# The FFN's output norm on VectorE in two passes instead of four, with beta added to X ahead of it on GpSimd

## The chip, the cores and the metric

The kernel runs on one core of a Trainium2 chip. The metric is the device time of one execution in microseconds; lower is better. A core has five engines that run their own instruction streams and meet only at semaphores: TensorE (PE in the profile, its weight loads PEld), VectorE (DVE), ScalarE (ACT), GpSimd (POOL), and SyncE (SP), which here only issues transfers.

## The reference

Two layers of cross attention and feed-forward network over 2048 tokens of width 512. What the change touches is the tail of the first layer's FFN:

```python
def _layernorm(x, gamma, beta):
    mu = jnp.mean(x, axis=-1, keepdims=True)
    var = jnp.var(x, axis=-1, keepdims=True)
    return (x - mu) * jax.lax.rsqrt(var + LN_EPS) * gamma + beta
h = jax.nn.relu(jnp.einsum('bsh,hi->bsi', hidden_states, up_w)) ** 2
shared_out = jnp.einsum('bsi,ih->bsh', h, down_w)
...
return _layernorm(shared_out + routed_out, ln_gamma, ln_beta)
...
x = x + _L0_xattn_ref(_layernorm(x, axis=-1), ctx_4096, ...)
x = x + _L0_ffn_ref(_layernorm(x, axis=-1), ...)
x = x + _L1_xattn_ref(_layernorm(x, axis=-1), ctx_4096, ...)
x = x + _L1_ffn_ref(_layernorm(x, axis=-1), ...)
```

So with y the FFN's output of a token, X becomes X + (y - mean) * r * gamma + beta, where r is the inverse root of the variance. Both gamma and beta are rows of 512 numbers.

## The kernel before

X (2048 x 512, float32) stays in SBUF all the time as 16 tiles of 128 tokens; a chunk is 4 tiles. Every large product is made of float16 matmuls on a high and a low half, three passes per product; ScalarE writes the high half of an operand, VectorE the low half.

The order of work on every engine is written out by hand, and every dependence is a counting semaphore. There are three long stretches:

1. **The first layer's attention**, from the start to about 1012 us, 8 head groups by 4 chunks.
2. **The first layer's FFN**, chunk by chunk, about 1012 to 1273 us. A chunk has 12 `job`s (numbers 0 to 11: UP, FC1 and EX products; after each, ScalarE and VectorE make the halves), then `ffn_down` and `ffn_fc2` for each of its 4 tiles. Behind those VectorE does four things per tile n: `y_of` (lines 1928 and 1930) gets y out of PSUM and counts `f_y`, `y_stats` takes mean and variance, ScalarE's `y_root` and VectorE's `newton` (lines 647 to 658) make r, and then `y_norm` and `y_add_to_x` finish the tile. y is in the buffer yn, one for all tiles but the last, whose y is in y_last (R in the profile).
3. **The second layer**, tile by tile. Its first tiles are started early: tile 0's attention is woven into chunks 2 and 3 (`ffn_last` is chunk 3), tile 1's into the end of chunk 3 and into `step_one`, which also begins the experts of tile 0. From `attn_step(2)` on, about 1304 us, the steps repeat.

`y_norm` and `y_add_to_x` of a tile stand at these places in VectorE's order: tiles 0, 1, 2 of each chunk in the chunk's tail (the stretch of `ffn_down` and `ffn_fc2`); the chunk's last tile in the next chunk, `y_stats` before job 1, `y_norm` before job 4, `y_add_to_x` before job 5 (for chunk 3: `y_norm` before job 4, `y_add_to_x` after it); tiles 14 and 15 in `step_one`. So in `step_one`:

```python
                less_max(n, 1)
                y_norm(NT - 2)
                y_add_to_x(NT - 2)
                mask_of(0)
                ...
                y_norm(NT - 1)
                y_add_to_x(NT - 1)
                norm_stats(dve, attn_stat(n + 2), 1, x_tile(n + 2), True)
```

`mask_of(0)` begins with a read of a PSUM bank (line 1986) that TensorE waits for before it reuses the bank (`pe.wait_ge(r_lg, n)` ahead of a transposition, line 716).

Other names: `chunk_xn` (line 697) and `tile_lo` (line 704) make the normed tiles of the next chunk in the tail of a chunk; `n_xn` counts the normed tiles, so a tile of X is no longer read for the FFN's input once `n_xn` has passed it. Line 1901 is the square of a job on VectorE, 1903 its low half, 1907 the low half of an FC1 or EX job; 1399 is ScalarE's relu of a job; 2071 the low half of the probabilities; 1501 ScalarE's copy of the turned probabilities; 2039 the copy that ends the keys' preparation, before SP's DMA transpose. GpSimd splits weights until about 1012 us (lines 516, 530, 567, 576), clears buffers (605 to 620), and from 1289 us on adds up experts (line 629). gamb and betb, gamma and beta copied to all partitions, lie in R5 (R in the profile).

Of the kernel before, what the change touches and what calls it, by code (L numbers as in the profile page):

```python
# [25 lines left out]
ALU = mybir.AluOpType  # L26
# [7 lines left out]
NT = NTOK // P  # L34
NC = 4
CH = NTOK // NC
TC = CH // P
# [33 lines left out]
def build(nc, x, ctxT, wB, wX, biasB, bo, gam, bet, lnw, be, bg, w_split, out):  # L71
    with ExitStack() as stack:
        def sb(name, cols, dt=F16):
            return stack.enter_context(nc.sbuf_tensor(name, [P, cols], dt))[:, :]

        def sem(name):
            return stack.enter_context(nc.semaphore(name))
# [5 lines left out]
        X = sb("X", NT * D, F32).rearrange("p (t d) -> p t d", t=NT)  # L83
# [14 lines left out]
        ystat = sb("ystat", 16, F32)  # L98
# [51 lines left out]
        gamb, betb = R5[:, 0:D], R5[:, D:2 * D]  # L150
# [85 lines left out]
        const_in, out_done = sem("const_in"), sem("out_done")  # L236
# [9 lines left out]
        n_xn, n_hi, n_lo, n_turned, n_stored = (sem("n_" + s) for s in "xn hi lo turned stored".split())  # L246
# [7 lines left out]

        u_mm, u_rel, u_sq, u_hi, u_lo = (sem("u_" + s) for s in "mm rel sq hi lo".split())
        g_mm, g_top, g_sum = sem("g_mm"), sem("g_top"), sem("g_sum")
        f_mm, f_rt, f_y, f_t, f_g, f_b, f_add = (sem("f_" + s) for s in "mm rt y t g b add".split())
        y_bn, y_mv, y_arg, y_ln, y_r0, y_a, y_a2, y_b, y_r = (sem("y_" + s) for s in "bn mv arg ln r0 a a2 b r".split())

        a_q, a_qhi, a_qlo, a_kv, a_kvhi, a_klo, a_kdup = (sem("a_" + s) for s in "q qhi qlo kv kvhi klo kdup".split())  # L260
# [11 lines left out]
        z0_ready = sem("z0_ready")  # L272
# [17 lines left out]
        def attn_stat(n):  # L290
            return n * 2 + 30 if not isinstance(n, int) or n > 1 else (28, 33)[n]
# [7 lines left out]
        def chunk_first(c):  # L299

            return c * TC + NT + TC + (1 if c == 2 else 0)
# [202 lines left out]
        def _(pool):  # L504
            g = nc.gpsimd
# [57 lines left out]
            def spare_piece(conv, slot, arrivals, stored, row_scale=None):  # L563
                alone(pool, raw_in[slot], arrivals * 16)
                src, hi, lo = raw[:, slot, :], staged[:, 0:2048], staged[:, 2048:4096]
                if row_scale is None:
                    g.tensor_scalar(src, src, WS, 1.0, ALU.mult, ALU.mult).then_inc(w_scaled, 1)
                else:
                    for k in range(KC):
                        last = g.tensor_scalar(src[:, k * D:(k + 1) * D], src[:, k * D:(k + 1) * D],  # L570
                                               row_scale[:, k:k + 1], WS, ALU.mult, ALU.mult)
                    last.then_inc(w_scaled, 1)
                if stored is not None:
                    alone(pool, st_out, stored * 16)
                alone(pool, w_scaled, conv + 1)
                g.tensor_scalar(hi, src, 1.0, 1.0, ALU.mult, ALU.mult).then_inc(w_hi, 1)
                pool.wait_ge(w_hi, conv + 1)
                rest(src, hi, lo)
# [21 lines left out]
            for m in range(3):  # L600
                conv = EXL + m
                spare_piece(conv, conv % 2, conv // 2 - 1, NX - 3 + m)

            pool.wait_ge(y_mm, 8 * 16)
            g.memset(TILE0.ks[:, :, :, 3, :], 0.0).then_inc(z0_ready, 1)
            g.memset(TILE0.qs[:, :, 3, :], 0.0).then_inc(z0_ready, 1)
            pool.wait_ge(n_lo, attn_stat(0) + 1)
            pool.wait_ge(z0_ready, 2)
            g.memset(TILE0.V[64:P, :, 1, :], 0.0).then_inc(z0_ready, 1)

            pool.wait_ge(u_mm, 12 * NC)
            pool.wait_ge(g_mm, NC)
# [28 lines left out]
        def newton(dve, s, k, n, sem_r0, sem_a, sem_a2, sem_b, sem_r):  # L641

            v_, r0, a_, b_, r_ = (s[:, m * k:(m + 1) * k] for m in (0, 2, 3, 4, 5))
            dve.wait_ge(sem_r0, n + 1)
            if k == 1:
                dve.sem_inc(sem_a, 1)
                nc.vector.tensor_scalar(b_, v_, r0, r0, ALU.mult, ALU.mult).then_inc(sem_a2, 1)  # L647
            else:
                nc.vector.tensor_tensor(a_, v_, r0, ALU.mult).then_inc(sem_a, 1)
                dve.wait_ge(sem_a, n + 1)  # L650
                nc.vector.tensor_tensor(b_, a_, r0, ALU.mult).then_inc(sem_a2, 1)
            dve.wait_ge(sem_a2, n + 1)
            nc.vector.tensor_scalar(a_, b_, -0.5, 1.5, ALU.mult, ALU.add).then_inc(sem_b, 1)
            dve.wait_ge(sem_b, n + 1)
            if k == 1:
                nc.vector.tensor_scalar(r_, r0, a_, None, ALU.mult).then_inc(sem_r, 1)
            else:
                nc.vector.tensor_tensor(r_, r0, a_, ALU.mult).then_inc(sem_r, 1)
            dve.wait_ge(sem_r, n + 1)
# [97 lines left out]
        def x_tile(n):  # L757
            return X[:, n, :] if isinstance(n, int) else X[:, ds(n, 1), :].rearrange("p a d -> p (a d)")
# [864 lines left out]
        def _(dve):  # L1623
            v = nc.vector
# [243 lines left out]
            def y_tile(n):  # L1868
                return y_last if isinstance(n, int) and n == NT - 1 else yn
# [10 lines left out]
            def y_norm(n):  # L1880
                newton(dve, ystat[:, 8:14], 1, n, y_r0, y_a, y_a2, y_b, y_r)
                y = y_tile(n)
                v.tensor_scalar(y, y, ystat[:, 6:7], ystat[:, 13:14], ALU.subtract, ALU.mult).then_inc(f_t, 1)
                dve.wait_ge(f_t, n + 1)
                v.tensor_tensor(y, y, gamb, ALU.mult).then_inc(f_g, 1)

            def y_add_to_x(n):
                y = y_tile(n)
                dve.wait_ge(f_g, n + 1)
                v.tensor_tensor(y, y, betb, ALU.add).then_inc(f_b, 1)  # L1890
                dve.wait_ge(f_b, n + 1)
                v.tensor_tensor(x_tile(n), x_tile(n), y, ALU.add).then_inc(f_add, 1)

            def job(c, q):
                kind, m = JOBS[q]
# [36 lines left out]
            def ffn_chunk(c):  # L1932
                ahead = c == 2
                for q in range(12):
                    if q in (1, 4, 5) and c > 0:

                        {1: y_stats, 4: y_norm, 5: y_add_to_x}[q](c * TC - 1)
                    if ahead and q == 2:
                        norm_stats(dve, attn_stat(0), 0, x_tile(0), True)
                    if ahead and q == 5:  # L1940
                        norm_apply(dve, attn_stat(0), 0, x_tile(0), TILE0.yn)
                    if ahead and q == 6:
                        tile_lo(dve, attn_stat(0), 0, TILE0.yn, 0)
                    if ahead and q == 11:
                        q_lo(0)
                        kv_lo(0)

                    if 7 <= q < 11:
                        v.bn_stats(cbn[:, q - 7, :], x_tile(c * TC + TC + (q - 7))).then_inc(n_bn, 1)
                    if q == 11:  # L1950
                        chunk_var(dve, c + 5, chunk_first(c))
                    if q == 9:
                        gate_sums(c)
                    job(c, q)
# [16 lines left out]
                for t in range(TC):  # L1971
                    n = c * TC + t
                    y_of(c, t)
                    if t == TC - 1:
                        break
                    y_stats(n)
                    if t == 0:
                        xlo(2)
                        xlo(3)
                    y_norm(n)  # L1980
                    y_add_to_x(n)
# [113 lines left out]
            def step_one():  # L2095
# [5 lines left out]
                y_of(NC - 1, TC - 1)  # L2101
# [4 lines that stand above are left out]
                row_sums(n, 1)  # L2106
# [6 lines left out]
                expert(0, 1)  # L2113
# [3 lines that stand above are left out]
                out_scale(n, 1)  # L2117
# [165 lines left out]
```

## Time and profile before

| what | value |
|---|---|
| time before, median of 3 runs | 1778.09 us (1776.77 to 1781.56) |
| the profiled execution's own time | 1777.49 us |
| its span, first to last instruction | 1775.7 us |
| TensorE busy | 1689.4 us, 95% of the span |
| VectorE busy | 1209.6 us, 68% |
| ScalarE busy | 716.1 us, 40% |
| GpSimd busy | 485.0 us, 27% |

Times in rows are microseconds from the span's start, durations of one instruction in nanoseconds where a row says so. An arrow in square brackets names the idle time that the engine had just before the row, and the line whose end released it. A busy TensorE is modelled and says little of how fast it goes; its idle time is what to look for.

### The profile page before, as it was taken

The page shows a single profiled execution, that of the slowest core. Times are in us where ns is not written, and L with a number is a line of the kernel's source. Part 1 is how long each engine was busy: PE and PEld are TensorE (multiplying, and loading weights), DVE is VectorE, ACT ScalarE, POOL GpSimd, SP SyncE. Part 2 cuts the span into 40 slices and gives each one's busy share as a digit, 9 for nine tenths or more (in the row PEclk, how much of TensorE's full clock was granted, in tenths as well). Part 3 has the DMA queues.
Part 4 walks back from the last instruction along what each step waited for, and adds up shares of the span by engine and source line. Part 5 has one row for each costly group of instructions (what it writes and reads, how often), then busy time and mean ns, then how long its engine had stood idle before and what let it go on. Part 6 is the DMA issues. An engine that isn't in the chain of part 4 may idle for free. (4 is left out here: it accounts for less than half of the span.)

```text
span 1775.7 us, 31943 instructions
## 1 busy us (share of the span) xinstructions
PE 1689.4 (95%) x12512; PEld 889.1 (50%) x12512; DVE 1209.6 (68%) x2304; ACT 716.1 (40%) x1295; POOL 485.0 (27%) x371
## 2 busy tenths in 40 slices
PE   5889999999999999999999999998999999999998
PEld 2444555555555555555455544444444545455443
DVE  5776666665656565656566577777888888888873
ACT  5443433333333333333333423234455555445442
POOL 0143570702605308028300000000023333233334
PEclk9899999999999999999999999999999999999999
DMA  6122151411412304114421230011453554544340
GB/s 243 36 60 72 49 178 13 143 48 27 164 25 81 110 14 143 49 47 156 131 73 25 68 93 9 16 24 48 155 107 72 92 87 84 93 81 95 71 86 18
DMA packets 231213, 141.52 MB, mean 80 GB/s; under 512 B 215072, under 2 KB 215328, under 8 KB 223136
## 3 DMA queue, kind: packets, MB, share of 16 engines
q1 hardware_dynamic: 163488, 122.77, 25.2%
q10 hardware_dynamic: 67584, 16.79, 5.4%
q8 instruction: 99, 1.62, 0.4%
q14 instruction: 42, 0.34, 0.1%
HBM read 65.60 MB, written 20.97 MB: 49 GB/s over the span
## 5 line engine op out<-in xcount | busy, mean ns | idle before, releaser
L774 PE MATMUL bank<-R 128*128 128x512 f16 (+1 forms) x7152 | 1294.9, 341 | 23.9 <-DVE R L1664 8.6
L774 PEld LDWEIGHTS bank<-R 128*128 128x128 f16 x7152 | 585.0, 98 | 671.6 <-issue 32.0
L1664 DVE SCALAR_TENSOR_TENSOR R<-bank,biases,R 128x512 f16<-128x512 f32 x288 | 204.4, 746 | 221.3 <-ACT R L1242 178.6
L629 POOL TENSOR_TENSOR R<-R 128x512 f32<-128x512 f32 x112 | 144.7, 1292 | 319.8 <-ACT R L1450 317.4
L1242 ACT ACTIVATE R<-bank,biases 128x512 f16<-128x512 f32 x128 | 87.6, 686 | 258.8 <-PE bank L774 249.4
L516 POOL TENSOR_SCALAR R<-R 128x2048 f32<-128x2048 f32 (+1 forms) x20 | 33.1, 1654 | 415.6 <-PE bank L774 351.3
L1450 ACT ACTIVATE R<-R,msk 128x512 f32<-128x512 f32 x128 | 90.0, 718 | 113.5 <-DVE R L2015 113.3
L774 PE MATMUL bank<-CT,R 128*128 128x512 f16 x384 | 95.0, 400 | 22.8 <-DVE CT L1638 11.5
L1676 DVE SCALAR_TENSOR_TENSOR R<-bank,R 64x512 f16<-64x512 f32 x64 | 44.0, 688 | 98.8 <-ACT R L1250 98.4
L1749 DVE SCALAR_TENSOR_TENSOR X<-bank,X 128x512 f32<-128x512 f32 x128 | 86.7, 683 | 32.3 <-PE bank L774 32.1
L2015 DVE SCALAR_TENSOR_TENSOR R<-bank,R 128x512 f32<-128x512 f32 x128 | 85.2, 678 | 28.2 <-PE bank L774 27.5
L1250 ACT ACTIVATE R<-bank 64x512 f16<-64x512 f32 x128 | 75.7, 592 | 54.0 <-PE bank L774 52.9
L774 PE MATMUL bank<-R,CT 128*128 128x128 f16 x1536 | 91.0, 219 | 0.0
L774 PEld LDWEIGHTS bank<-R,CT 128*128 128x128 f16 x1536 | 88.5, 98 | 1.3 <-issue 0.6
L1277 ACT ACTIVATE AW<-AW 128x512 f32<-128x512 f32 x64 | 40.3, 630 | 119.7 <-DVE AW L1719 119.7
L774 PE MATMUL bank<-AW,R 128*128 128x512 f16 x384 | 88.2, 379 | 0.0
L1256 ACT ACTIVATE R<-bank,biases 128x512 f16<-128x512 f32 x128 | 80.7, 684 | 0.9 <-PE bank L820 0.9
L530 POOL TENSOR_TENSOR R<-R 128x512 f16<-128x512 f32 x68 | 79.1, 1194 | 1.7
L530 POOL TENSOR_TENSOR AW<-R,AW 128x512 f16<-128x512 f32 x64 | 78.0, 1250 | 1.3
L1282 ACT ACTIVATE AW<-AW 128x512 f16<-128x512 f32 x64 | 40.3, 630 | 82.0 <-DVE AW L1730 82.0
L774 PEld LDWEIGHTS bank<-CT,R 128*128 128x128 f16 x384 | 38.7, 102 | 66.6 <-issue 19.5
L820 PE MATMUL bank<-AW,R 128*128 128x256 f16 x512 | 67.2, 274 | 4.2 <-DMA AW<-AW 2.6
(161 smaller groups left out, 1624.6 us busy)
## 6 DMA issues: line engine op xcount, KB each, us to landing
R<-in_wB SPq DMA_DIRECT2D x16, 1024.0 KB, 5.9
R<-in_wX SPq DMA_DIRECT2D x16, 1024.0 KB, 4.8
w_split<-AW SPq DMA_DIRECT2D x16, 1024.0 KB, 4.8
R<-w_split SPq DMA_DIRECT2D x12, 1024.0 KB, 7.0
R<-in_ctxT SPq DMA_DIRECT2D x4, 1024.0 KB, 10.0
X<-in_x SPq DMA_DIRECT2D x4, 1024.0 KB, 13.9
out<-X SPq DMA_DIRECT2D x16, 256.0 KB, 2.0
R<-in_wB SPq DMA_DIRECT2D x7, 512.0 KB, 5.6
```

The lines of the kernel that those rows point to most:

```text
L530: last = g.tensor_tensor(lo[:, q], src[:, q], hi[:, q], ALU.subtract)
L629: g.tensor_tensor(acc, acc, tmp[:, e % 2, :], ALU.add).then_inc(e_acc, 1)
L774: last = pe.matmul(dst, a(sa), b(sb_), start=(k == 0), stop=(k == m - 1))
L820: last = pe.matmul(out_v[:, :, bb, :], V[:, b, p, :], PTb[:, b * 256:(b + 1) * 256], start=(p == 0), stop=(p == 1))
L1242: sc.activation(qT[:, 0, :, j, :], banks[j % 2].rearrange("p (b l) -> p b l", l=64), ACT.Identity, bias=bias_col(g * HG, j)).then_inc(p_hi, 1)
L1250: last = sc.activation(V[64 * half:64 * half + 64, odd:BC:2, 0, :], v[64 * odd:64 * odd + 64], ACT.Copy, scale=UN)
L1256: sc.activation(oT[:, 0, :, jb * P:(jb + 1) * P], banks[6 + jb % 2].rearrange("p (h n) -> p h n", h=HG), ACT.Identity, bias=bias_col(g, 40 ...
L1450: sc.activation(dst, tmp[:, e % 2, :], ACT.Relu, scale=msk[:, 16 + e:17 + e]).then_inc(e_rel, 1)
L1664: v.scalar_tensor_tensor(out=dst, in0=src, scalar=bias, in1=hi, op0=ALU.add, op1=ALU.subtract).then_inc(done, 1)
L1676: last = v.scalar_tensor_tensor(out=V[0:64, odd:BC:2, 1, :], in0=vv[h], scalar=UN, in1=V[h, odd:BC:2, 0, :], op0=ALU.mult, op1=ALU.subtract)
L1749: v.scalar_tensor_tensor(out=xt, in0=banks[6 + t % 2], scalar=UN2, in1=xt, op0=ALU.mult, op1=ALU.add).then_inc(y_add, 1)
L2015: v.scalar_tensor_tensor(out=tmp[:, e % 2, :], in0=banks[2 + e % 2], scalar=UN, in1=beb[:, e, :], op0=ALU.mult, op1=ALU.add).then_inc(e_bi ...
```

## The change

`y_norm` has one operation instead of two: (y - mean) * gamma. `y_add_to_x` has one instead of two: y * r + X. Both are SCALAR_TENSOR_TENSOR, with the mean or r as a scalar per partition and two full operands from SBUF. Beta is added to X by a new function on GpSimd, `add_beta`, for each of 16 tiles, once the tile has been normed for the FFN's input (`n_xn`); the semaphore `f_b`, counted by VectorE before, now counts these additions, and the last operation on VectorE waits for it. `add_beta` of chunks 0 to 2 stands ahead of a MEMSET on GpSimd, that of chunk 3 behind it.

```diff
+            def add_beta(c):
+                for t in range(TC):
+                    pool.wait_ge(n_xn, (NT if c == 0 else chunk_first(c - 1)) + t + 1)
+                    x = X[:, c * TC + t, :]
+                    if c > 0 or t > 0:
+                        pool.wait_ge(f_b, c * TC + t)
+                    g.tensor_tensor(x, x, betb, ALU.add).then_inc(f_b, 1)
...
+            pool.wait_ge(z0_ready, 2)
+            pool.wait_ge(const_in, 80)
+            for c in range(NC - 1):
+                add_beta(c)
+            pool.wait_ge(f_b, TC * (NC - 1))
             pool.wait_ge(n_lo, attn_stat(0) + 1)
-            pool.wait_ge(z0_ready, 2)
             g.memset(TILE0.V[64:P, :, 1, :], 0.0).then_inc(z0_ready, 1)
+            pool.wait_ge(z0_ready, 3)
+            add_beta(NC - 1)
+            pool.wait_ge(f_b, NT)
...
             def y_norm(n):
                 newton(dve, ystat[:, 8:14], 1, n, y_r0, y_a, y_a2, y_b, y_r)
                 y = y_tile(n)
-                v.tensor_scalar(y, y, ystat[:, 6:7], ystat[:, 13:14], ALU.subtract, ALU.mult).then_inc(f_t, 1)
-                dve.wait_ge(f_t, n + 1)
-                v.tensor_tensor(y, y, gamb, ALU.mult).then_inc(f_g, 1)
+                v.scalar_tensor_tensor(out=y, in0=y, scalar=ystat[:, 6:7], in1=gamb, op0=ALU.subtract, op1=ALU.mult).then_inc(f_g, 1)
 
             def y_add_to_x(n):
                 y = y_tile(n)
                 dve.wait_ge(f_g, n + 1)
-                v.tensor_tensor(y, y, betb, ALU.add).then_inc(f_b, 1)
                 dve.wait_ge(f_b, n + 1)
-                v.tensor_tensor(x_tile(n), x_tile(n), y, ALU.add).then_inc(f_add, 1)
+                v.scalar_tensor_tensor(out=x_tile(n), in0=y, scalar=ystat[:, 13:14], in1=x_tile(n),
+                                       op0=ALU.mult, op1=ALU.add).then_inc(f_add, 1)
```

VectorE's rows in `step_one`, where tile 14 is finished ahead of line 1986, stand so before:

```order
909 L647 TENSOR_SCALAR ystat<-ystat 128x1
910 L653 TENSOR_SCALAR ystat<-ystat 128x1
911 L656 TENSOR_SCALAR ystat<-ystat 128x1
912 L1883 TENSOR_SCALAR yn<-yn,ystat 128x512
913 L1885 TENSOR_TENSOR yn<-yn,R 128x512
914 L1890 TENSOR_TENSOR yn<-yn,R 128x512
915 L1892 TENSOR_TENSOR X<-X,yn 128x512
916 L1986 SCALAR_TENSOR_TENSOR lgt<-bank,bgb 128x8
```

and so in the changed kernel (its lines are numbered 14 or 16 higher):

```order
881 L663 TENSOR_SCALAR ystat<-ystat 128x1
882 L669 TENSOR_SCALAR ystat<-ystat 128x1
883 L672 TENSOR_SCALAR ystat<-ystat 128x1
884 L1899 SCALAR_TENSOR_TENSOR yn<-yn,ystat,R 128x512
885 L1905 SCALAR_TENSOR_TENSOR X<-yn,ystat,X 128x512
886 L2000 SCALAR_TENSOR_TENSOR lgt<-bank,bgb 128x8
```

Four full-width operations between `newton` and the read of the bank have become two; nothing else moved there.

GpSimd's rows from the clearing of tile 0's buffers to the first addition of experts, before:

```order
89 L605 MEMSET R 128x16x16
90 L606 MEMSET R 128x32x16
91 L609 MEMSET R 64x2x128
92 L614 MEMSET R 128x16x16
93 L615 MEMSET R 128x32x16
94 L617 MEMSET R 64x2x128
95 L620 MEMSET R 64x2x128
96 L629 TENSOR_TENSOR R<-R 128x512 x7
```

and in the changed kernel:

```order
89 L614 MEMSET R 128x16x16
90 L615 MEMSET R 128x32x16
91 L611 TENSOR_TENSOR X<-X,R 128x512 x12
92 L622 MEMSET R 64x2x128
93 L611 TENSOR_TENSOR X<-X,R 128x512 x4
94 L630 MEMSET R 128x16x16
95 L631 MEMSET R 128x32x16
96 L633 MEMSET R 64x2x128
97 L636 MEMSET R 64x2x128
98 L645 TENSOR_TENSOR R<-R 128x512 x7
```

Sixteen additions of 128x512 came in, twelve ahead of the MEMSET of tile 0's V and four behind it. The orders of TensorE, ScalarE and SP have the same rows as before.

## Rows read from the trace of the kernel before

**Rows 1.** Stages: length, busy time (instructions) of PE, PEld, DVE, ACT, POOL, then granted clock

```profile
1192.00:1304.00 112.00, 96.97 (x755) 49.35 (x753) 88.00 (x192) 50.63 (x101) 4.36 (x7) 0.97 0.30 103
1283.00:1286.30 3.30, 3.30 (x9) 1.07 (x8) 3.12 (x8) 0.00 (x0) 0.31 (x1) 0.50 0.15 60
1304.40:1700.00 395.60, 392.33 (x3179) 199.20 (x3180) 326.58 (x768) 199.16 (x433) 131.01 (x102) 1.00 0.46 85
```

**Rows 2.** Waits of TensorE from 1040 to 1300: total us, times, longest

```profile
PE bank L1069 <- ACT R L1501: 4.8, 1, 4.8
PE bank L716 <- DVE lgt L1986: 3.1, 1, 3.1
...
PE bank L774 <- DVE R L1907: 2.3, 3, 1.1
```

**Rows 3.** Timeline of step_one, tile 14: start, us, engine, line

```profile
1278.36 0.55 DVE L1883 TENSOR_SCALAR yn<-yn,ystat 128x512 f32<-128x512 f32 x1
...
1278.94 0.69 DVE L1885 TENSOR_TENSOR yn<-yn,R 128x512 f32<-128x512 f32 x1
...
1281.00 0.16 DVE L1986 SCALAR_TENSOR_TENSOR lgt<-bank,bgb 128x8 f32<-128x8 f32 x1
...
1281.22 0.62 PE L716 MATMUL bank<-ident,R 128*128 128x128 f16 x8 [3.14 <-DVE lgt L1986]
```

**Rows 4.** Instructions of lines 1664, 1749 and 1735: ns min/median/max, first and last start

```profile
L1664 DVE SCALAR_TENSOR_TENSOR R<-bank,biases,R x288: 732/744/754, 23.5 to 1000.8; 128x512 f16<-128x512 f32 x144
L1749 DVE SCALAR_TENSOR_TENSOR X<-bank,X x128: 673/682/693, 80.1 to 1012.4; 128x512 f32<-128x512 f32 x128
L1735 DVE TENSOR_TENSOR AW<-AW x64: 680/684/2373, 56.0 to 991.9; 128x512 f16<-128x512 f32 x64
```

**Rows 5.** Timeline of VectorE and GpSimd where both work, tile 15

```profile
1289.72 1.44 POOL L629 TENSOR_TENSOR R<-R 128x512 f32<-128x512 f32 x1 [4.16 <-ACT R L1450]
...
1290.07 1.64 DVE L1885 TENSOR_TENSOR R<-R 128x512 f32<-128x512 f32 x1
```

**Rows 6.** Timeline of the start of chunk 2 and of its jobs 4 to 6

```profile
1129.20 0.60 ACT L1399 ACTIVATE R<-bank 128x512 f32<-128x512 f32 x1 [4.02 <-PE bank L774]
...
1130.22 0.69 DVE L1901 TENSOR_TENSOR R<-R 128x512 f32<-128x512 f32 x1
...
1138.27 2.76 PE L774 MATMUL bank<-R 128*128 128x512 f16 x12 [1.07 <-DVE R L1907]
...
1147.82 0.62 PE L716 MATMUL bank<-ident,R 128*128 128x128 f16 x8 [1.70 <-DVE R L704]
```

**Rows 7.** Timeline of the start of chunk 3 and of its jobs 5 to 8

```profile
1195.19 0.60 ACT L1399 ACTIVATE R<-bank 128x512 f32<-128x512 f32 x1 [3.29 <-PE bank L774]
...
1196.03 0.69 DVE L1901 TENSOR_TENSOR R<-R 128x512 f32<-128x512 f32 x1
...
1211.08 0.69 DVE L1892 TENSOR_TENSOR X<-X,yn 128x512 f32<-128x512 f32 x1
...
1215.04 1.07 PE L1052 MATMUL bank<-ident,R 128*128 128x128 f16 x16 [1.15 <-DVE R L2071]
```

**Rows 8.** Timeline around y_of of tile 14

```profile
1258.62 6.64 PE L774 MATMUL bank<-R 128*128 128x512 f16 x30
...
1265.89 0.74 DVE L1928 TENSOR_SCALAR R<-bank,rsum 128x512 f32<-128x512 f32 x1
...
1273.86 1.07 PE L1052 MATMUL bank<-ident,R 128*128 128x128 f16 x16 [0.79 <-DVE R L2071]
```

**Rows 9.** Timeline of TensorE at the start of the repeating steps

```profile
1304.35 0.41 PE L1042 MATMUL bank<-R 48*128 48x64 f16 x16 [2.94 <-DMA R<-R]
```

**Rows 10.** Timeline of the tail of chunk 2

```profile
1169.68 10.53 PE L774 MATMUL bank<-R 128*128 128x512 f16 x48 [0.70 <-DVE R L1903]
...
1171.63 1.29 DVE L704 TENSOR_TENSOR R<-R 128x512 f16<-128x512 f32 x2 [0.29 <-ACT R L709]
...
1174.65 0.69 DVE L1930 SCALAR_TENSOR_TENSOR yn<-bank,R 128x512 f32<-128x512 f32 x1
```

More of the change, by code:

```diff
@@ L256, in build @@
         g_mm, g_top, g_sum = sem("g_mm"), sem("g_top"), sem("g_sum")
-        f_mm, f_rt, f_y, f_t, f_g, f_b, f_add = (sem("f_" + s) for s in "mm rt y t g b add".split())
+        f_mm, f_rt, f_y, f_g, f_b, f_add = (sem("f_" + s) for s in "mm rt y g b add".split())
         y_bn, y_mv, y_arg, y_ln, y_r0, y_a, y_a2, y_b, y_r = (sem("y_" + s) for s in "bn mv arg ln r0 a a2 b r".split())
```

## The prediction

> **What bounds the kernel now.** I read the stages first [rows 1]. From 1304.4 to 1700 TensorE idles 3.3 of 395.6 us at full granted clock: TensorE is the bound there, and whatever is gained before 1304 is carried to the end unchanged. From 1192 to 1304, where chunk 3 and the first tiles of layer two are woven together, it idles 15.0 of 112 us. So the question is which of its waits end on VectorE behind an operation that goes away. The waits [rows 2] name them: 4.8 us once for ScalarE's line 1501, 3.1 us once for line 1986, 2.3 us in three pieces for line 1907. The timelines then say what stands ahead of these lines on VectorE [rows 3, 6, 7, 8, 9]. VectorE is busy 88.0 of the 112 us, but that share decides nothing: most of the 16 tiles' norms stand where TensorE has other work.
>
> **The price of one tile.** Before, the four operations take 2.64 us from the start of line 1883 to the start of line 1986 behind them (1278.36 to 1281.00) [rows 3]: a step from a dependent operation to the next is its duration and some 0.03 us (1883 to 1885 is 0.58 us for a 0.55 us operation), and an independent one begins some 0.08 us before the end. The new operation is not in the trace with all its operands. The nearest rows: a scalar_tensor_tensor of this size with a constant 682 ns, with a scalar per partition 744 ns, both with one input from PSUM [rows 4]. I take 0.75 us, the row with the same kind of scalar; the other end is 0.68 us. Nothing suggests less, since a pass of two full inputs costs 0.68 to 0.69 us in every form. Two of them take 0.75 + 0.03 + 0.75 - 0.08 = 1.45 us, so a tile saves 1.19 us (1.33 at 0.68 us). Apart: `y_norm` goes from 1.19 to 0.67 us (saves 0.52) and `y_add_to_x` from 1.33 (2.64 less 1.31) to 0.67 us (saves 0.66). 16 tiles are 19 us of VectorE's time. Most of that is idle time gained.
>
> **Where a tile's saving reaches TensorE.** Every shift below is relative to what precedes it, so the terms add.
>
> - *Chunks 0 and 1, tails and jobs 4, 5.* Nothing: after each, a job's square waits for ScalarE's relu, which waits for TensorE, and TensorE's own work covers VectorE.
> - *Start of chunk 2.* The first square (line 1901) begins at 1130.22 behind `y_of` of tile 7, while its relu ended at 1129.80 [rows 6]. Savings in chunk 1's tail let it start at 1129.85. The chain of jobs 0 to 2 alternates between ScalarE and VectorE without slack until TensorE's wait at 1138.27 (1.07 us). Term **0.37**.
> - *Tile 7 in jobs 4, 5.* The `y_norm` part is swallowed by the wait for job 4's relu. The `y_add_to_x` part stands straight in the chain to line 704, for which TensorE waits 1.70 us at 1147.82 [rows 6]. Term **0.66**.
> - *Start of chunk 3.* Relu ends 1195.79, square at 1196.03 [rows 7]: term **0.19**, by the same chain.
> - *Tile 11 in chunk 3.* Again only `y_add_to_x` (line 1892 at 1211.08) counts; behind it come job 5's low half, the row sums and line 2071, for which TensorE waits 1.15 us at 1215.04 [rows 7]. From there the waits for 1907, 2071 and then ScalarE's 1501 hang on the same chain, so the shift lasts. Term **0.66**.
> - *Tile 12.* Nothing: VectorE waits for TensorE's product behind it.
> - *Tile 13.* It could bring 1.19, but `y_of` of tile 14 needs the matmuls that end at 1258.62 + 6.64 = 1265.26, and starts at 1265.89 [rows 8]. With 0.05 us for the semaphore, term **0.58**; TensorE's next wait on that chain is the 0.79 us at 1273.86.
> - *Tile 14.* All of it stands ahead of line 1986, for which TensorE waits 3.14 us [rows 3]. Term **1.19**.
> - *Tile 15.* Line 1885 took 1.64 instead of 0.69 us beside an addition on GpSimd [rows 5]. Before, the stretch from line 1883 (0.58 us ahead of 1290.07) to its end was 0.58 + 1.67 + 0.72 + 0.61 = 3.58 us. After, the first new operation ends at 1290.24 in the old times, GpSimd's addition (1.27 us when alone, an estimate from 1.44 us with a short wait) goes in between, and the second can end at 1292.25: 2.68 us. Term **0.9**; if VectorE gets in first, 3.58 - 1.45 = 2.13. Behind it stand the next tile's query and key, their DMA transposes, and TensorE's wait of 2.94 us for them at 1304.35 [rows 9]. That whole wait is preserved, so the shift goes on.
>
> Sum: 0.37 + 0.66 + 0.19 + 0.66 + 0.58 + 1.19 + 0.9 = 4.55 us.
>
> **What is added.** The twelve plus four additions on GpSimd (about 1.27 us each, 20 us) meet an engine that is nearly idle (4.36 of 112 us) [rows 1]. The MEMSET behind the first twelve still waits for chunk 2, as it did, so nothing queued there is late: the adds of chunk 2 are released in the tail of chunk 1. The last VectorE operation of a tile waits for an addition made a chunk earlier: no wait. The cost is elsewhere. The adds run exactly when VectorE norms the next chunk, at the head of a chunk's tail, with operations that have two inputs in SBUF. Beside GpSimd such operations stretch: line 1885 by 0.95 us [rows 5], line 1735 from 0.68 to as much as 2.37 us [rows 4]. The Trainium skill speaks against this change here ("SBUF — State Buffer", section "Who interferes with whom"): VectorE and GpSimd share a port pair that is locked for a whole instruction, also by a VectorE operation with two SBUF inputs while GpSimd reads SBUF; the rows agree.
>
> In chunk 2's tail I follow it: the first add delays the first operation of line 704 (1171.63) [rows 10] by 1.0 us, the second add its second one by 1.3 us, the third and fourth fall beside `y_of` and the statistics, which do not stretch. Delay 2.4 us. `y_of` of tile 8 then ends at 1175.34 + 2.4 = 1177.7; TensorE wants that bank 39 matmuls after 1169.68, at 10.53/48 = 0.22 us each, about 1178.2. Just hidden. Three tiles at 1.19 (3.6 us) then more than pay it back before the next chunk begins, which the terms 0.37 and 0.19 need. The bounds are 0 and 4 x 1.27 = 5.1 us per tail. At the start of chunk 0 the adds meet jobs 0 and 1, where VectorE has waits of its own; I put 0, at most 0.5.
>
> The profiled execution took 1777.49 us, 0.6 under the median of the three runs shown. 1777.5 - 4.6 = 1772.9; against the median, 1778.1 - 4.6 = **1773.5 us**. The likeliest case alone is 1772 to 1775. A measurement of this kernel can tell about 0.3% (5.3 us) from no change, and this is 0.26%.
>
> **Rivals.**
>
> *Lost in the ports, slower than before.* If each of the four adds of a tail holds VectorE up for its whole 1.27 us, VectorE is 5.1 - 3.6 = 1.5 us late at the start of chunks 2 and 3. The 0.56 us of the two starts are lost and 1.5 us each is paid, and tile 8's bank is 5.1 - 2.9 = 2.2 us late for TensorE. Together 5.8 us against 4.6 gained: about 1779.3. For it: stretches of that size exist [rows 4, 5]. Against: the adds of tiles 2 and 3 of a chunk are released only after line 697, when operations reading PSUM follow. It decides from 3.6 us of delay per tail on.
>
> *Mostly hidden.* Only the direct steps in `step_one` pay, and ScalarE or a landing time takes the place of VectorE behind 1215 or 1304 (line 1501's wait of 4.8 us is ended by ScalarE [rows 2], the one at 1304.35 by a DMA [rows 9]). Then about 1 to 2.5 us: 1776.3. Against: in both places the releaser's own input comes late from VectorE.
>
> *More than the sum.* The granted clock is 0.50 from 1283.0 to 1286.3 [rows 1], shortly after the wait of 3.14 us, which would shrink to 1.95. TensorE may stay at 2.4 GHz. That gives little by itself, since the turned probabilities are still to be waited for. A similar dip after the 4.8 us wait (which keeps its length) would give back half of some 3.4 us, 1.7, if it went. With tile 15's lucky order (1.2 more): about 1770.6.
>
> **Chances.** The sum holds 0.56, lost in the ports or worse 0.12, mostly hidden 0.18, more than the sum 0.14. The range takes in the other cases down to 1770.5 and up to 1778.5, leaving about 2 in 10 outside. Faster by over 0.3% (below 1772.8) is all of the last case and 4 in 10 of the first: 0.37. Slower by over 0.3% needs more than 10 us lost in the ports, beyond what the bounds give in one place: 0.07. The rest is 0.56.
>
> **What would show it.** The new operations take 0.75 us (0.68 if the scalar is free), and the stretch of tile 14 is 1.45 us. The wait for the bank read (line 2000 there) is 1.95 us instead of 3.14, and the one of 1.70 us at 1147 is 1.04. Line 720 (704 before) is stretched in tails, by 2 to 3 us in each, and chunk 2's third `ffn_down` does not wait for `y_of`. The stretch from 1304 on keeps its length, and begins 4.6 us sooner. Wrong it would be if TensorE waits anew in a tail or at a chunk's start, if the shift at 1215 is gone again by 1242, or if the transposes land at the old time.

## The result and the profile after

| | the kernel before | the changed kernel |
|---|---|---|
| median, runs of the same job | 1781.41 us (15 runs) | 1771.3 us (15 runs, 1765.89 to 1778.21) |
| ratio, 95% interval | | 0.9955 (0.9942 to 0.9969) |
| the profiled execution, span | 1777.49, 1775.7 us | 1772.58, 1770.8 us |

The change makes the kernel 0.45% faster, 8.0 us by the ratio. Two more jobs gave 0.9968 and 0.9954 (below); the three together are 0.42%, 7.5 us. The profiled pair differs by only 4.9 us. The forecast was 4.6 us. One of the 15 runs of the kernel before took 5328 us, and one in a later job 2150 us; the ratios leave such slow runs out, and without the first the median before is 1779.75 us.

TensorE's waits in the changed kernel from 1008 to 1300 us, against [rows 2]:

```profile
PE bank L1085 <- ACT R L1517: 4.8, 1, 4.8
...
PE bank L732 <- DVE lgt L2000: 1.9, 1, 1.9
```

The wait for the bank read has gone from 3.1 to 1.9 us; the one for ScalarE's copy has kept its length. The new instructions on VectorE, and GpSimd's additions, by line (count, busy us, mean ns):

```profile
L1899 DVE SCALAR_TENSOR_TENSOR yn<-yn,ystat,R 128x512 f32<-128x512 f32 x15 | 11.3, 752 | 0.5
L1905 DVE SCALAR_TENSOR_TENSOR X<-yn,ystat,X 128x512 f32<-128x512 f32 x15 | 11.2, 750 | 0.4
L1905 DVE SCALAR_TENSOR_TENSOR X<-R,ystat,X 128x512 f32<-128x512 f32 x1 | 1.6, 1641 | 0.0
L611 POOL TENSOR_TENSOR X<-X,R 128x512 f32<-128x512 f32 x16 | 23.0, 1435 | 106.0 <-DVE R L713 104.6
```

The new operations take 0.75 us each, as taken from the row with a scalar per partition [rows 4], but for the one of tile 15 that met an addition on GpSimd (1.64 us). Tile 14 in `step_one`, against [rows 3]:

```profile
1276.15 0.75 DVE L1899 SCALAR_TENSOR_TENSOR yn<-yn,ystat,R 128x512 f32<-128x512 f32 x1
...
1276.93 0.75 DVE L1905 SCALAR_TENSOR_TENSOR X<-yn,ystat,X 128x512 f32<-128x512 f32 x1
...
1277.60 0.16 DVE L2000 SCALAR_TENSOR_TENSOR lgt<-bank,bgb 128x8 f32<-128x8 f32 x1
...
1277.82 0.62 PE L732 MATMUL bank<-ident,R 128*128 128x128 f16 x8 [1.95 <-DVE lgt L2000]
```

From 1276.15 to 1277.60 is 1.45 us where 2.64 stood. Further places where TensorE or VectorE showed a shift, against [rows 6 to 9]; the 48 small matmuls with g0w are a chunk's gate:

```profile
1081.66 1.35 PE L790 MATMUL bank<-g0w,R 128*128 128x8 f16 x48
...
1139.79 1.35 PE L790 MATMUL bank<-g0w,R 128*128 128x8 f16 x48
...
1146.08 0.62 PE L732 MATMUL bank<-ident,R 128*128 128x128 f16 x8 [1.03 <-DVE R L720]
...
1204.19 1.36 PE L790 MATMUL bank<-g0w,R 128*128 128x8 f16 x48
...
1212.49 1.07 PE L1068 MATMUL bank<-ident,R 128*128 128x128 f16 x16 [1.15 <-DVE R L2085]
...
1232.03 1.02 PE L1085 MATMUL bank<-R 128*128 128x16 f16 x32 [4.83 <-ACT R L1517]
1232.90 7.76 PE L790 MATMUL bank<-R 128*128 128x512 f16 x24
1240.50 0.61 PE L1095 MATMUL bank<-ident,R 128*128 128x128 f16 x8
...
1271.64 1.07 PE L1068 MATMUL bank<-ident,R 128*128 128x128 f16 x16 [0.20 <-DVE R L2085]
...
1291.45 0.69 DVE L2035 TENSOR_TENSOR R<-bank,R 128x512 f16<-128x512 f32 x1 [0.55 <-ACT R L1476]
...
1299.36 0.61 PE L1058 MATMUL bank<-R 48*128 48x64 f16 x16 [2.11 <-DMA R<-R]
```

and the same places of the kernel before, as far as they have not stood yet:

```profile
1082.41 1.35 PE L774 MATMUL bank<-g0w,R 128*128 128x8 f16 x48
...
1140.87 1.35 PE L774 MATMUL bank<-g0w,R 128*128 128x8 f16 x48
...
1206.07 1.36 PE L774 MATMUL bank<-g0w,R 128*128 128x8 f16 x48
...
1234.58 0.98 PE L1069 MATMUL bank<-R 128*128 128x16 f16 x32 [4.83 <-ACT R L1501]
1235.42 6.87 PE L774 MATMUL bank<-R 128*128 128x512 f16 x24
1242.12 0.61 PE L1079 MATMUL bank<-ident,R 128*128 128x128 f16 x8
...
1296.10 0.69 DVE L2021 TENSOR_TENSOR R<-bank,R 128x512 f16<-128x512 f32 x1 [0.55 <-ACT R L1460]
```

Absolute starts mislead here: the FFN begins at 1012.37 us before and at 1011.90 after (start of the last operation of line 1749, 1765 in the changed kernel, in the first layer's attention), in code that the change does not touch. All shifts below have these 0.47 us taken off. The gate of chunk 1 is then 0.28 us earlier, that of chunk 2 0.61, the transpositions at 1146 1.27, the gate of chunk 3 1.41, the 16 transpositions at 1212 2.08, and still 2.08 at 1232. At 1240 only 1.15 is left, at 1271 it is 1.75, at the end of the bank read's wait 2.93, at the queries' low half (1291.45) 4.18, and at the scores of tile 2 (1299.36) 4.52.

The loss at 1240 is in the clock. Two stretches of TensorE, before and after (length, PE busy, then granted clock):

```profile
1235.20:1238.60 3.40, 3.40 (x22) 0.51 0.33 140
```

```profile
1231.00:1237.60 6.60, 5.57 (x44) 0.50 0.43 179
1279.00:1282.00 3.00, 3.00 (x17) 0.50 0.94 399
```

Both first stretches lie at the end of the same 4.83 us wait, but in the changed kernel the clock stays at half (1.2 instead of 2.4 GHz) for almost twice as long, so the 24 matmuls behind it take 7.76 instead of 6.87 us. The second row answers to 1283.0 in [rows 1]: the wait ahead of it is 1.2 us shorter now, and in this profile the clock falls all the same.

The tail of chunk 2, against [rows 10]:

```profile
1167.95 13.77 PE L790 MATMUL bank<-R 128*128 128x512 f16 x63 [0.70 <-DVE R L1917]
1169.28 3.12 POOL L611 TENSOR_TENSOR X<-X,R 128x512 f32<-128x512 f32 x2 [22.83 <-DVE R L713]
1169.89 3.06 DVE L720 TENSOR_TENSOR R<-R 128x512 f16<-128x512 f32 x2 [0.29 <-ACT R L725]
...
1173.49 2.91 POOL L611 TENSOR_TENSOR X<-X,R 128x512 f32<-128x512 f32 x2 [1.09 <-DVE R L713]
...
1174.68 0.69 DVE L1944 SCALAR_TENSOR_TENSOR yn<-bank,R 128x512 f32<-128x512 f32 x1
```

VectorE's pair of line 720 takes 3.06 us where it took 1.29: 1.77 us of delay beside the first two additions, none beside the other two. TensorE's 63 matmuls run through it without a wait. `y_of` of tile 8 (line 1944) starts 0.5 us later after the FFN's start than before, and not 1.77, since the chunk had begun earlier.

### The profile page after: what moved, and what is told of

Read it like the earlier page. It is cut to its first block and busy times, and to the rows that moved or that the text cites. A ratio compares the mean times of both kernels' runs of the same rounds, so it can differ in the third digit from the quotient of the medians.

```text
span 1770.8 us, 31960 instructions
## 1 busy us (share of the span) xinstructions
PE 1690.3 (95%) x12512; PEld 889.7 (50%) x12512; DVE 1198.3 (68%) x2272; ACT 715.8 (40%) x1295; POOL 508.2 (29%) x387
```

## The experiments

In the table the FFN's start is set to zero. "Chunk 2" is the start of the 8 transpositions there (1147.82 us before), "chunk 3" that of the 16 transpositions (1215.04), "scores" that of tile 2's (1304.35), and "rest" the time from the scores to the end. All in us. Where a kernel has two or three profiles, their values stand side by side.

| kernel | chunk 2 | chunk 3 | scores | rest | median | ratio to before, 95% |
|---|---|---|---|---|---|---|
| before | 135.45, 135.45 | 202.67, 202.68 | 291.98, 291.48 | 471.35, 471.49 | 1778.69 | 0.9999 (0.9982 to 1.0016) |
| changed | 134.18, 134.17, 134.17 | 200.59, 200.58, 200.58 | 287.46, 287.32, 286.15 | 471.44, 470.10, 469.81 | 1772.29; 1770.62 | 0.9968 (0.9952 to 0.9985); 0.9954 (0.9938 to 0.9971) |
| no_beta | 134.20 | 200.62 | 287.60 | 472.89 | 1773.38 | 0.9971 (0.9956 to 0.9987) |
| beta_only | 134.11 | 200.46 | 287.48 | 473.01 | 1774.41 | 0.9970 (0.9954 to 0.9987) |
| beta_three | 139.60 | 209.58 | 296.07 | 470.59 | 1777.24 | 1.0004 (0.9989 to 1.0019) |
| last_two | 135.45 | 202.67 | 289.64 | 473.07 | 1774.58 | 0.9983 (0.9969 to 0.9998) |
| first_fourteen | 134.17 | 200.58 | 289.42 | 473.30 | 1777.63 | 1.0000 (0.9984 to 1.0017) |
| later | 133.50 | 199.25 | 286.45 | 471.60 | 1770.65 | 0.9964 (0.9949 to 0.9979) |
| copy_only | 134.17 | 200.58 | 289.75 | 471.78 | 1775.67 | 0.9986 (0.9967 to 1.0006) |
| later_copy | 133.52, 133.52 | 199.27, 199.26 | 283.86, 284.29 | 471.46, 471.63 | 1768.25; 1770.34 | 0.9954 (0.9932 to 0.9975); 0.9939 (0.9916 to 0.9961) |

Up to chunk 3's transpositions a profile repeats to 0.05 us, and the scores to 0.5 to 1.3. A median can only be compared with that of the kernel before in the same job: 1779.85 us for the first four rows, but 1777.06 for the changed kernel's second value; 1777.56 for beta_three to later; 1777.06 for copy_only and later_copy; 1782.34 for later_copy's second value. Whole times of one kernel scatter by some 3.2 us (standard deviation of a run). So the table's first columns say where time goes, and the ratios only whether it does.

**Both kernels once more** (before_again: no edit).

> The kernel before, unchanged, as the yardstick of the others. Theory A (the change is worth the sum of its terms, 4.5 us, and the rest of the 8 us measured is where and how often TensorE's granted clock falls): its runs scatter over some 8 us with two groups, around 1776 and 1782 us, and the ratio to itself is 1.000 within 0.2%. Rival B (the change is worth 8 us of waits, and the profiled pair happened to show only 4.9): the scatter is of one group and the profile of before would show more waits on VectorE than the one I have.

> The changed kernel, unchanged. Theory A: the waits of TensorE between 1012 and 1300 us are the same to 0.1 us as in its first profile, the scatter of its runs is that of half-clock stretches, in steps of about 1.7 us or a multiple of it, and the ratio lies between 0.994 and 0.998. Rival B: the ratio is again 0.9955 or less with a profile whose waits differ from the first.

The measurement finds the kernel before equal to itself (0.9999), and the gain of the change is 0.32% here. The kernel before's 12 runs scatter from 1773.2 to 1783.7 us without two groups, unlike what theory A expected; its range for the ratio, 0.994 to 0.998, holds. The traces repeat the shifts: 1.28 us at chunk 2, 2.10 at chunk 3, 4.2 at the scores. The longer stretch at half clock near 1232 came again in after_again.

**no_beta**: the changed kernel without any addition of beta (all of `add_beta` is gone), so its output lacks beta; GpSimd adds nothing in the FFN.

```diff
-                    g.tensor_tensor(x, x, betb, ALU.add).then_inc(f_b, 1)
-                dve.wait_ge(f_b, n + 1)
```

> The changed kernel without beta at all (the output lacks it; nothing on GpSimd, no wait for it). If the ports cost nothing that counts, as forecast (2.4 us of delay per tail, hidden): same time as the changed kernel, within 0.5 us in the span up to the first repeating step. If contention costs on the path: faster than the changed kernel by 1 to 4 us. Line 720's stretched pairs (3.1 us in place of 1.3) are gone in both.

The pair of line 720 (706 there) is back at 1.29 us in the tail:

```profile
1169.13 1.29 DVE L706 TENSOR_TENSOR R<-R 128x512 f16<-128x512 f32 x2 [0.29 <-ACT R L711]
```

and nothing that TensorE sees has moved: 134.20, 200.62 and 287.60 against 134.18, 200.59 and 287.46. The 1.8 us of stretching per tail is hidden. At the start of chunk 0 the additions cost nothing either: chunk 1's gate is 0.28 us earlier than before with them, and 0.26 without.

**beta_three**: GpSimd adds beta, subtracts it and adds it again, 48 operations.

```diff
+                    k = 2 * (c * TC + t)
+                    g.tensor_tensor(x, x, betb, ALU.add).then_inc(f_t, 1)
+                    pool.wait_ge(f_t, k + 1)
+                    g.tensor_tensor(x, x, betb, ALU.subtract).then_inc(f_t, 1)
+                    pool.wait_ge(f_t, k + 2)
                     g.tensor_tensor(x, x, betb, ALU.add).then_inc(f_b, 1)
```

> The changed kernel with three full-width operations on GpSimd per tile in place of one (X + beta, minus beta, plus beta; 48 in all), so that the port beside VectorE is taken three times as long in each chunk's tail. If the additions cost nothing in time because the tails have some slack and no more (theory: a delay of about 1.8 us per tail is hidden, TensorE's third ffn_down of chunk 2 would wait from about 3 us on), VectorE's y_of of a chunk's first tile is now 3 to 6 us later, TensorE waits in the tails, and 3 to 8 us of the gain are lost: the time is between 1775 and 1780 us. If the ports never matter (rival: GpSimd gives way to VectorE, or the tails have slack for all of it), the time is that of the changed kernel within 1.5 us and TensorE's waits are the same.

The cover is there, but thin. TensorE's waits have a new first row, and the timeline of the same tail shows how VectorE and GpSimd take turns:

```profile
PE bank L795 <- DVE yn L1949: 4.9, 4, 1.4
```

```profile
1171.14 3.06 DVE L725 TENSOR_TENSOR R<-R 128x512 f16<-128x512 f32 x2 [0.29 <-ACT R L730]
1172.06 1.59 POOL L614 TENSOR_TENSOR X<-X,R 128x512 f32<-128x512 f32 x1
1173.73 1.60 POOL L616 TENSOR_TENSOR X<-X,R 128x512 f32<-128x512 f32 x1
1174.12 2.90 DVE L718 TENSOR_SCALAR R<-X,cstat 128x512 f32<-128x512 f32 x2
...
1177.84 0.69 DVE L1949 SCALAR_TENSOR_TENSOR yn<-bank,R 128x512 f32<-128x512 f32 x1
...
1178.59 5.35 PE L795 MATMUL bank<-R 128*128 128x512 f16 x24 [0.80 <-DVE yn L1949]
```

The first pair costs no more than with one addition per tile, but now line 718, an operation with one full input, is stretched too (2.90 instead of 1.00 us), `y_of` ends 1.9 us later behind the pair's start, and TensorE waits 0.80 us; so in the change itself some 1.1 us of cover are left in this tail. By the trace the scores come 8.6 to 9.9 us later than in the changed kernel's profiles, which is more than the 3 to 8 us expected, and the ratio of 1.0004 says that the whole gain is lost. The rival "lost in the ports" is a real mechanism, with more additions than the change has.

**beta_only**: beta on GpSimd, but VectorE keeps three operations: (y - mean) * r, times gamma, plus X. Against the kernel before, with `add_beta` as in the change:

```diff
             def y_add_to_x(n):
-                v.tensor_tensor(y, y, betb, ALU.add).then_inc(f_b, 1)
```

> Only beta moves to GpSimd: VectorE has three operations per tile (mean and root, gamma, addition to X), so a tile saves 0.72 us instead of 1.19. By the terms: 0.37 + 0.72 + 0.19 + 0.72 + 0.58 + 0.72 + about 0.7 for tile 15 = 4.0 us, nearly as much as the whole change, since the part ahead of job 4 is swallowed anyway. If VectorE's total is what counts: 0.72/1.19 = 60% of the change, so 2.7 of the 4.5 us in the profile.

At chunks 2 and 3 this is even 0.06 and 0.12 us earlier than the full change (134.11, 200.46). There only `y_add_to_x` reaches TensorE, once per chunk, and its plain addition takes 0.69 us where the fused operation takes 0.75. The fusion of the remaining operations pays at tiles 14 and 15. TensorE waits 2.41 us for the bank read where it waits 1.95 in the changed kernel and 3.14 before, and the stretch of tile 15 from line 1899 to line 747 behind it is 2.86 us (1287.50 to 1290.36) where it is 2.35 in the changed kernel and 3.60 before. Its scores come at 287.48, but in an execution with a shorter stretch at half clock near 1234. Beside the third profile of the changed kernel, which had a short one too, they are 1.3 us late (286.15), so beta's move alone brings most of the gain, as expected. The timed difference to the changed kernel, 0.02% and 2.1 us of median in the same job, is within the scatter.

**last_two, first_fourteen**: tiles 14 and 15 alone in the new form, or tiles 0 to 13 alone.

```diff
+                if n >= 14:
                     v.scalar_tensor_tensor(out=y, in0=y, scalar=ystat[:, 6:7], in1=gamb, op0=ALU.subtract, op1=ALU.mult).then_inc(f_g, 1)
+                    return
+                v.tensor_scalar(y, y, ystat[:, 6:7], ystat[:, 13:14], ALU.subtract, ALU.mult).then_inc(f_t, 1)
...
```

> Only tiles 14 and 15 in the new form, the other 14 as in the kernel before. By the terms: 1.19 (tile 14) + 0.9 (tile 15) = 2.1 us gained between the start of the FFN and the scores of tile 2 (291.5 to 292.0 us before), and TensorE's wait for the bank read in step_one is 1.9 us. Rival: the gain is shared with earlier tiles through ScalarE or the landing of the transposes, and these two alone give 0 to 1 us, or all of the 4.2 to 4.5 us. If the measured gain of 7 to 8 us comes from the tiles in proportion, this one is 3.3 to 3.8 us faster than before.

> Tiles 0 to 13 in the new form, 14 and 15 as before. By the terms as measured: 0.6 at chunk 2's start, 0.67 (tile 7), 0.14 at chunk 3's start, 0.67 (tile 11), up to 0.58 (tile 13), so 2.1 to 2.7 us less from the FFN's start to the scores of tile 2, and TensorE's wait for the bank read in step_one is 3.1 us as before. Rival: what comes early before step_one is lost there to ScalarE or a transfer, and the gain is under 1 us.

Against 291.73 (mean of two) the scores come 2.09 and 2.31 us earlier, 4.4 together, so the terms add in the trace as the forecast had it. TensorE's wait for the bank read is 1.95 in the one and 3.14 in the other:

```profile
1284.73 0.62 PE L740 MATMUL bank<-ident,R 128*128 128x128 f16 x8 [1.95 <-DVE lgt L2018]
```

```profile
1280.83 1.03 PE L740 MATMUL bank<-ident,R 128*128 128x128 f16 x8 [3.14 <-DVE lgt L2018]
```

The timed ratios (0.17% and 0.00%) add to less than the change's 0.42%. The mean granted clocks differ: 0.9882 in last_two and 0.9857 in first_fourteen, the lowest of all, against 0.9870 for the kernel before beside them. Over 233 runs a mean clock lower by 0.001 went with 1.5 us more, so that this is 2 us in either direction. Corrected for it, the two are 1.0 and 2.2 us faster, each with a standard error of 0.6 to 0.9.

**later**: the norms' two operations moved to where VectorE idles.

```diff
-                y_norm(c * TC - 1)
                 job(c, 4)
-                y_add_to_x(c * TC - 1)
                 job(c, 5)
...
                 out_lo(0, 1)
+                y_norm(c * TC - 1)
+                y_add_to_x(c * TC - 1)
                 y_of(c, 0)
...
-                y_norm(NT - 2)
-                y_add_to_x(NT - 2)
                 mask_of(0)
                 row_sums(n, 1)
                 probs_lo(n, 1)
+                y_norm(NT - 2)
+                y_add_to_x(NT - 2)
...
```

(tile 7's likewise to job 9 of chunk 2, tile 15's behind `out_scale(1, 1)`.)

> The changed kernel with the norms' last two operations moved to where VectorE idles: tile 7's from jobs 4 and 5 of chunk 2 to before job 9, tile 11's from jobs 4 and 5 of chunk 3 to before y_of of tile 12, tile 14's behind mask_of and the low half of the probabilities, tile 15's behind out_scale. If the theory holds that only what stands ahead of a value that TensorE waits for counts, the 8 transposes at 1146 in chunk 2 come 0.67 us earlier, the 16 at 1212 come 1.3 us earlier in all, the wait of 1.95 us for the bank read falls below 0.5, and the scores of tile 2 come 1.3 to 3.5 us earlier than in the changed kernel (287.3 to 287.5 us after the FFN's start). Rival: ScalarE and the DMA transposes then end the same waits, and it gains less than 1 us.

Chunk 2's transpositions come 0.67 us earlier and chunk 3's 1.33, exactly the `y_add_to_x` of tiles 7 and 11 and no more. The wait for the bank read is gone. But the scores come only 0.9 us earlier than in the first two profiles of the changed kernel, and 0.3 us later than in the third, whose stretch at half clock near 1238 was short as it was here. That is what the rival said (less than 1 us), and not the expected 1.3 to 3.5. A new wait stands in `step_one`:

```profile
1283.05 1.02 PE L1085 MATMUL bank<-R 128*128 128x16 f16 x32 [3.51 <-ACT R L1517]
```

ScalarE's copy was ready at 1275.7 (end of the transpositions) and ran at 1281.08, behind the attention output's high half and the experts' work, which wait for VectorE. The ratio is that of the changed kernel.

**copy_only, later_copy**: that copy put ahead, in the changed kernel and in later.

```diff
                 norm_store(attn_turn(2), 1)
+                turned_p(n, 1)
                 out_hi(n, 0)
                 expert(0, 0)
                 y_root(NT - 1)
                 expert(0, 1)
-                turned_p(n, 1)
```

> The changed kernel with one edit on ScalarE in step_one: the copy of the turned probabilities of tile 1's second half (line 1517) stands ahead of the attention output's high half and the two experts' work instead of behind them. In the changed kernel TensorE never waits for it visibly in step_one, so nothing or up to 1 us: a time within 1.5 us of the changed kernel's.

> The kernel with the norms moved to idle places (later) plus the same edit on ScalarE. In later, TensorE's wait of 1.95 us for the bank read is gone, but a new wait of 3.51 us for ScalarE's copy at 1283 took its place: the copy was ready to run at 1275.7 and stood behind work that waits for VectorE. If that order is the cause, the wait of 3.51 us goes and the scores of tile 2 come 2 to 3.5 us earlier than in later (286.45 us after the FFN's start), 4 to 5 us earlier than in the changed kernel. Rival: VectorE's low half for the turned attention output or the transposes take its place, and it gains less than 1 us against later.

copy_only went against its expectation, 2.3 us or more slower. The copy now holds the queue instead:

```profile
1283.55 1.94 ACT L1517 ACTIVATE R<-bank 128x1024 f16<-128x1024 f16 x2 [4.83 <-PE bank L1068]
1285.37 0.42 ACT L1522 ACTIVATE R<-R 128x256 f16<-128x256 f32 x1
```

Line 1522 ran at 1283.84 in the changed kernel, whose FFN began 0.8 us later. VectorE waits 2.79 us for it, and TensorE 1.7 us for VectorE's low half after it. In later_copy these transpositions start 6.0 us sooner (265.4 us behind the FFN's start, in copy_only 271.4), the copy waits 1.93 us, TensorE's wait of 3.51 us is gone, and the scores come 2.6 us earlier than in later, as expected. Whether the same edit helps or hurts depends on what is ready first.

> The kernel of later_copy once more, for its interval: its first 9 runs scatter over 12 us. If the trace's 3.1 us against the changed kernel's 287.0 us (mean of three profiles, FFN's start to the scores of tile 2) are real, the scores come at 283.9 us again and the mean time is 9 to 11 us below that of the kernel before on the same chip; if the first profile was a lucky one, the mean is 6 to 8 us below, like the changed kernel.

The scores repeat (284.29). With its 6 runs the ratio is 0.9939 and the mean 11.7 us below that of the kernel before, a little more than the 9 to 11 us expected; over both jobs it is 0.53% below the kernel before, against 0.42% for the changed kernel. By the traces it is faster than the change by 3 us; the timed runs agree in sign and don't settle it.

**The changed kernel a third time.**

> The changed kernel as it is, to see how much of the measured gain repeats. If the traces' 4.2 to 4.5 us between the FFN's start and the scores of tile 2 are all there is, the mean over this job's runs is 4 to 5.5 us below that of the kernel before, after correction for the mean granted clock; if something outside the FFN also changed, 6 to 8 us.

0.9954 again, which is 7.7 us by the means and 6.8 after correction for the mean granted clock: the second case of the expectation, something outside the FFN changed too (see "From 1304 on" below). In this profile the stretch at half clock near 1238 is short, the 24 matmuls take 6.43 us, and the scores come at 286.15, 5.6 us earlier than before.

```profile
1237.63 6.43 PE L790 MATMUL bank<-R 128*128 128x512 f16 x24
```

## Why the prediction came out as it did

The measured 1771.3 us lies in the forecast's range, though below its likeliest case of 1772 to 1775, and the timed gain of 7.5 us is well above the sum of 4.55. That sum meets the 4.52 us that the first pair of traces shows between the FFN's start and the scores. The closeness is in part luck. Most terms were right to 0.05 us, but four misses cancel: 0.28, 0.35 and 0.34 us more than reckoned (chunk 1, tile 15, the landing), and 0.93 lost to the clock.

- **Chunks 0 and 1, "nothing": wrong, 0.28 us.** Chunk 1's first square stood behind `y_of` as chunk 2's did; the same reading that gave 0.37 for chunk 2 was not made for chunk 1. Before, its relu ended 1072.51 and the square began 1072.88; now it begins 1072.13, right behind the relu.
- **Starts of chunks 2 and 3:** 0.33 and 0.14 for 0.37 and 0.19. **Tiles 7 and 11:** 0.66 and 0.67 for 0.66 twice, with the wait at 1146.08 down to 1.03 us (1.04 was named); later took exactly the remaining two times 0.67.
- **Tile 13:** 0.60 for 0.58, the wait at 1271.64 down from 0.79 to 0.20. **Tile 14:** 1.18 for 1.19.
- **Tile 15: mis-sized.** From line 1899 to line 747 behind it is 1286.09 to 1288.44, 2.35 us, where 2.68 was forecast and 2.13 was the bound. GpSimd and VectorE did take turns. GpSimd's addition ended 1.14 us behind line 1899 (at 1287.98; 1.27 was reckoned), and line 1905 only 0.54 us behind that (0.75). The shift from the bank read to line 2035 is 1.25 instead of 0.9.

```profile
1286.09 0.75 DVE L1899 SCALAR_TENSOR_TENSOR R<-R,ystat 128x512 f32<-128x512 f32 x1
1286.33 1.65 POOL L645 TENSOR_TENSOR R<-R 128x512 f32<-128x512 f32 x1 [4.16 <-ACT R L1466]
1286.88 1.64 DVE L1905 SCALAR_TENSOR_TENSOR X<-R,ystat,X 128x512 f32<-128x512 f32 x1
```

- **The landing of the transposes** was taken as fixed. It took 7.91 us from line 2035 where it took 8.25, so 0.34 came on top.
- **The clock** was looked for on the side of a gain. In the first profile the dip after the bank read's wait did not go away though the wait fell to 1.95 us, and the one after the 4.83 us wait grew and cost 0.93, so that of the shift of 2.08 us only 1.15 was left at 1240. In the third profile it did not grow, and its scores come 1.3 us earlier than the first one's (286.15 against 287.46). The dip after the bank read was missing there (granted clock 1.00 from 1282 to 1286), which, as the forecast said, brought little by itself: from the bank read to the scores the third profile gains 1.55 us on the kernel before, the first 1.60.
- **Ports.** A delay of 2.4 us was forecast for chunk 2's tail, 1.77 measured, and hidden as forecast (no_beta). The rows agree with the Trainium skill ("SBUF — State Buffer", section "Who interferes with whom"), by which a VectorE instruction with two SBUF inputs and a GpSimd instruction that reads SBUF shut each other out for a whole instruction. Its list of what else can take the shared pair has tensor_scalar too, in the modes that use both ports, and beta_three's line 718 was stretched, 2.90 instead of 1.00 us.
- **From 1304 on** the length was to stay: 471.35 and 471.49 us before, 471.44, 470.10 and 469.81 after. It did not, and the agreement of the first pair is chance. The first profile of the changed kernel lost some 1.5 us to a stretch of 3.4 us at half clock right at the scores (1299.2 to 1302.6; the 12 matmuls there took 4.12 instead of 2.75 us), which no other of these five profiles has. What all three profiles of the changed kernel gained is in TensorE's waits for transfers in the repeating steps, before and after:

```profile
PE bank L1069 <- DMA R<-R: 4.0, 12, 1.1
PE bank L1085 <- DMA R<-R: 1.9, 6, 0.9
```

The kernel before has 4.0 and 3.9 us of them in its two profiles, the changed kernel 1.9, 2.4 and 1.7. Some 0.9 us of that is one wait, here before and after:

```profile
1360.35 0.96 PE L1069 MATMUL bank<-R 128*128 128x16 f16 x32 [1.07 <-DMA R<-R]
1355.96 0.96 PE L1085 MATMUL bank<-R 128*128 128x16 f16 x32 [0.19 <-DMA R<-R]
```

In the kernel before a transfer of 8 KB of instructions (queue q14 in the profile) runs beside the DMA transposes that this wait is for, 1.4 us before it ends, in both profiles; last_two and beta_only have it too, and waits of 1.14 and 1.11 us. In the changed kernel's three profiles it is not there, and the wait is at most 0.19 us. no_beta has it one wait earlier (0.96 us at 1325). The forecast had no term for this. That the transfer of instructions causes the wait was not tried by an edit, and the traces do not say why its place moved.

**What stays open.** Over three jobs the gain is 7.5 us with an interval of about 1.5 to either side. The traces give 4.75 in the FFN (mean of three against two) and 1.0 behind the scores. The runs' mean clocks differ the same way, 0.9866 and 0.9867 before against 0.9871 and 0.9873 after, worth some 0.8 us. About 1 us, less than the interval, has no place that a trace shows. Whether fewer pauses of TensorE make half-clock stretches rarer in most executions is not shown; it would need many profiles of each kernel.

## What to carry to other kernels

A pass saved on an engine that is 68% busy is worth what stands between it and a value that the bound engine waits for: of 19 us less work on VectorE 4.3 to 5.6 us arrived by the scores, in eight places of which the timeline named seven beforehand. In two of them (tiles 7 and 11) moving the remaining operation into an idle stretch gave as much again as shortening it had, at chunk 3; by the scores most of that was lost again until ScalarE's copy was moved too. When a wait is taken away, read which queue releases the next one and what is ready first there. The same edit on ScalarE cost 2.3 us or more in one kernel and gave 2.2 to 2.6 in the other. Judge gains under 0.5% by the distance between two marks in the trace and then by many runs, and never by one execution's total, which here differed by up to 9 us (FFN's start at 1007.74 to 1016.99 us) before the changed code was reached.

## What the runs showed of the hardware

- Back-to-back additions on GpSimd beside a pair of two-input operations on VectorE take turns with them: the pair goes from 1.29 to 3.06 us. With three times the additions on GpSimd (beta_three) the first pair still takes 3.06 us, the next one 3.44. GpSimd loses as well, 1.50 us each instead of 1.26.
- After an identical wait of 4.83 us with identical code around it, the stretch at half clock lasted 3.4 us in the profile of the kernel before and 6.6 us in that of the changed kernel, and in a third of the same changed kernel it was short again (24 matmuls in 6.43 us instead of 7.76).
- A transfer of 8 KB of instructions stands beside the DMA transposes in each of the five profiles (before twice, last_two, beta_only, no_beta) in which one of TensorE's regular waits for them, before 1400 us, is 0.96 to 1.14 us long; in the others it is 0.55 us or less. So some 0.9 us came and went in a place that no edit touched; that the one causes the other is not shown by an edit.
